# Seven products of the identity, with no reader, behind the transposes of the first unit of an eight-core graph network kernel

**Profiler page.** The page is one execution under the profiler, slowest core; times in us unless marked ns, Lnnn a source line. Parts: engine busy times, 40 slices in busy tenths (PEclk is TensorE's granted clock), DMA queues, the critical chain, the costliest instruction groups (busy, mean ns, idle before and its releaser), DMA issues.

```text
span 332.8 us, 7574 instructions; the slowest of 8 cores (330.0 to 332.8 us)
## 1 busy us (share of the span) xinstructions
PE 321.5 (97%) x2520; PEld 297.6 (89%) x2520; DVE 266.6 (80%) x747; ACT 261.2 (78%) x776; POOL 104.2 (31%) x146
## 2 busy tenths in 40 slices
PE   6789999999999999999999999999999999999994
PEld 6778998999888999998899999999989998999992
DVE  3689999999989899888888998796897875675443
ACT  2384996899968999899975799799889689866552
POOL 2121210110223143304325404433147155762430
PEclk9599999999999999999999999999999999999998
DMA  7977000000000000000000000000000000000122
GB/s 174 308 240 236 1 2 0 3 2 1 0 3 1 2 1 2 2 2 2 0 2 0 4 0 2 2 0 4 2 0 3 0 3 2 1 2 0 65 95 97
DMA packets 5509, 10.52 MB, mean 32 GB/s; under 512 B 736, under 2 KB 864, under 8 KB 5472
## 3 DMA queue, kind: packets, MB, share of 16 engines
q1 hardware_dynamic: 5472, 10.04, 9.6%
HBM read 7.94 MB, written 2.10 MB: 30 GB/s over the span
## 4 chain that ended last, share of the span: by engine, by line
PE 84%; ACT 6%; DVE 4%; issue 3%; DMA 1%; POOL 1%; POOLq 0%; ACTq 0%; DVEq 0%
PE bank L406 17%; PE bank L408 16%; PE bank L407 16%; PE bank L417 11%; PE bank L604 4%; PE bank L524 3%; PE bank L626 3%; PE bank L639 2%; PE bank L559 2%; PE bank L689 2%; PE bank L676 2%; PE bank L621 1%; DMA x<-in_x 1%; PE bank L589 1%; PE bank L590 1%
## 5 line engine op out<-in xcount | busy, mean ns | idle before, releaser
L1308 POOL TENSOR_TENSOR page<-page,stat 128x512 f32<-128x512 f32 x32 | 34.1, 1069 | 83.4 <-DVE stat L1157 46.7
L417 PE MATMUL bank<-ident,page 128*128 128x128 f32 x336 | 49.8, 276 | 0.6 <-DVE page L1026 0.4
L406 PE MATMUL bank<-page_f32r,mlp_w_hi 128*128 128x256 f32 x128 | 39.4, 308 | 4.1 <-DVE mlp_w_lo L962 2.4
L417 PEld LDWEIGHTS bank<-ident,page 128*128 128x128 f32 x336 | 38.9, 142 | 3.9 <-DVE page L1026 0.8
L408 PE MATMUL bank<-page_f32r,mlp_w_lo 128*128 128x256 f32 x128 | 37.2, 291 | 0.0
L407 PE MATMUL bank<-page_f32r,mlp_w_hi 128*128 128x256 f32 x128 | 37.2, 291 | 0.0
L1281 POOL TENSOR_TENSOR stat<-stat,eps_t 128x2 f32<-128x2 f32 x32 | 8.4, 263 | 73.6 <-DVE stat L1021 73.5
L406 PEld LDWEIGHTS bank<-page_f32r,mlp_w_hi 128*128 128x128 f32 x128 | 25.4, 199 | 5.4 <-DVE page_f32r L1042 4.1
L1026 DVE TENSOR_SCALAR page<-x,stat 128x256 f32<-128x256 f32 x64 | 23.6, 412 | 6.2 <-POOL stat L1283 6.0
L1017 DVE BATCH_NORM_STATS2 stat<-x 128x6 f32<-128x256 f32 x64 | 23.8, 414 | 4.4 <-DMA x<-in_x 4.2
L406 PE MATMUL bank<-fc_w_hi,page_f32r 128*128 128x512 f32 x64 | 25.8, 402 | 0.0
(11 more groups left out here) (206 smaller groups left out, 1125.0 us busy)
## 6 DMA issues: line engine op xcount, KB each, us to landing
x<-in_x SPq DMA_DIRECT2D x8, 256.0 KB, 10.4
out<-x SPq DMA_DIRECT2D x8, 256.0 KB, 2.1
page<-in_w_mlp SPq DMA_DIRECT2D x4, 256.0 KB, 6.0
page<-in_w_fc SPq DMA_DIRECT2D x4, 256.0 KB, 7.8
fc_a<-in_a_fc SPq DMA_DIRECT2D x1, 512.0 KB, 8.9
rows<-in_rows SPq DMA_DIRECT2D x1, 512.0 KB, 10.8
page<-in_w_hand SPq DMA_DIRECT2D x1, 256.0 KB, 8.7
page<-in_w_l1T SPq DMA_DIRECT2D x1, 256.0 KB, 12.0
```

Source lines behind the costliest of these rows:

```text
L406: nc.tensor.matmul(psum, lhs[0], rhs[0], start=start, stop=False)
L417: last = nc.tensor.transpose(psum[:, i * P:(i + 1) * P], s, ident[:, :])
L1308: nc.gpsimd.tensor_tensor(z, z, spread(row_inv(u)[:, g * HEADS:(g + 1) * HEADS]), ALU.mult).then_inc(S[f"b{l}_norm"], 1)
```

**Timings so far.**

| what | value |
|---|---|
| time, median of 3 | 334.26 us |
| the profiled execution: its own time, its span | 334.9 us, 332.8 us |
| spans of its 8 cores | 330.0 to 332.8 us |
| TensorE, VectorE, ScalarE, GpSimd busy | 97%, 80%, 78%, 31% |
| TensorE's share of the chain that ended last | 84% |
| granted clock from 12 to 13 us, cores 0 to 7 | 0.50, 1.00, 0.50, 0.50, 0.50, 0.50, 1.00, 0.50 |
| TensorE busy from 22 to 40 us, cores 0 to 7 | 18.00, 17.53, 18.00, 18.00, 18.00, 18.00, 17.58, 18.00 us |

**Computes.**

```python
h = jnp.maximum(_layernorm(x, axis=-1), 0.0)
out = relu(matmul(h, mlp1_w) + mlp1_b)      # mlp1_w is 256 x 512
# ... attention without a mask, mlp2, attention with the mask; then layers 1, 2 and 3
x = x + out
```

**Change tried.**

`warm` gets a third length of 7 products and is called once more, between `xt(0)` and `m1(0, 0)`. All products of `warm` now write to the bank of `m1(0, 0)` rather than to bank 7.

```diff
                     pe.wait_ge(ident_ready, 2)
-                    for _ in range((8, 4)[k]):
-                        nc.tensor.matmul(banks[7][:, 0:P], ident[:, :], ident[:, :], start=True, stop=True)
+                    for _ in range((8, 4, 7)[k]):
+                        nc.tensor.matmul(bank("m1", 0, 0)[:, 0:P], ident[:, :], ident[:, :], start=True, stop=True)
...
-                warm(0, 0); warm(0, 1); xt(0); m1(0, 0); m1(0, 1); xt(1); m1(1, 0); m1(1, 1); h1(0, 0); h1(0, 1); h1(1, 0); s1(0); xt(2); h1(1, 1)
+                warm(0, 0); warm(0, 1); xt(0); warm(0, 2); m1(0, 0); m1(0, 1); xt(1); m1(1, 0); m1(1, 1); h1(0, 0); h1(0, 1); h1(1, 0); s1(0); xt(2); h1(1, 1)
```

**Forecast.** TensorE was taken to bound the kernel. Core 7 would lose 1.5 us, but core 1 stays at 331.5 against core 7's 332.8, so 334.26 - 1.3 = 333.0 us, between 332.2 and 334.1.

**Effect.** Run time stayed within half a per cent, down by 0.15%.

| | before | changed |
|---|---|---|
| time, median of 21 | 334.33 us | 333.82 us |
| ratio, changed to before | | 0.9985, 95% interval 0.9978 to 0.9991 |
| profiled execution: its time, its span | 334.9, 332.8 us | 334.3, 332.2 us |
| products of TensorE, and busy time on the slowest core | 2520, 321.5 us | 2534, 322.0 us |

The kernel got faster by 0.51 us, clear of the noise and less than half of the forecast 1.3 us. The ratios, and the medians and means further down, leave out executions in which the cores of a die ran at a lower clock throughout.

What follows compares the result with a forecast made beforehand.

Steps and rivals of the forecast that it cites:

- the forecast 1.3 us: Fall of the slowest core's time, from core 7's 332.8 us to core 1's 331.5 us, which nothing shortens.
- seven products cost 3.0 us: In TensorE's idle 2.18 us after unit 0's transposes: seven at 0.43 us each, ending at about 10.7 us.
- the direct delay is 0 to 0.1 us: At unit 0's first weight products: three fit in at full clock before the second weight chunk at 11.17 us.
- unit 0's products save about 2.2 us at full clock: On core 7, 21 weight products take about 2.4 us, not 4.65; 2.0 us expected to reach unit 1's products.
- much of this lasts to the end: After unit 1 on core 7, TensorE is almost never idle; some is lost on late weights, leaving 1.5 us off.
- its strongest one to no gain: At unit 1's split, a 1.7 us gap drops the clock, moving the half-clock stretch onto unit 1's products: 334.3 us.
- the slowest core can't fall below the 331.5 us: Core 1 kept its clock before and still took 331.5 us against core 7's 332.8; nothing of it gets shorter.
- the forecast path: Filling unit 0's gap keeps TensorE's clock, takes 1.5 us off core 7, and lowers the slowest core by 1.3 us.
- The chance of 0.74 for more than 0.2%: For the whole kernel's time: faster by over 0.2% got 0.74, within 0.2% got 0.21, slower got 0.05.

**Why the prediction was right in direction and wrong in cause.**

The main cause of the measured gain is not the clock. The seven products lengthen TensorE's program by 28 instructions, which moves its last instruction load out of the last store. With 28 instructions that only wait, and no product, the kernel took 333.7 us, against 333.8 us for the changed kernel and 334.3 us for the old one on the same chip. With the seven products in the gap of unit 1 only, where the clock fell in unit 0's products as it did before the change, the ratio was 0.9977 (0.9966 to 0.9988). With the bank changed and no instruction added it was 1.0005.

The traces show where that comes from. The end, from the start of TensorE's last group of four products, took 5.1 to 5.3 us on 10 of 16 profiled cores with TensorE's old program length (the kernel before and the one with only the bank changed), and 4.3 to 4.4 us on the other six and on all 64 of the eight profiles with a longer one. On these ten cores an instruction load of 0.9 to 1.3 us was still running when the store's packets began, and the store landed 2.8 to 3.1 us after its issue instead of 2.0 to 2.1. On the other six the load was over at least 1.3 us before the store's first packet, or began after its last. On all ten the store's last packet ended 1.0 us after the load did (0.99 to 1.02 us), with single packets of 2 KB one behind the other. So the store's end follows the load's. That it does so because a part of the store stands behind the load on one DMA engine is a reading of these packets, and wasn't tried by itself.

Shown is that the end shortens when the program grows by these 28 instructions, and that this alone gives the change's time within 0.1 us. The intervals of the pair on that chip each hold 1, so the share of the clock in the kernel's time, near zero, is known to some 0.2% only; with the one odd execution of each left out, to about 0.2 us.

Where the clock's part went, in the stretch from unit 0's first weight product to unit 2's first transpose, from the traces (cores with late data left out, and three with the 28 waits, whose first weight product came 0.3 us late):

| clock in that stretch | it takes |
|---|---|
| never falls | 17.7 us |
| 3.4 us at half clock in unit 0's products | 18.7 us |
| 6.8 us at half clock in unit 0's products | 19.3 to 19.7 us |
| 3.4 us at half clock in unit 1's products | 19.2 us |

In unit 0's stretch TensorE waits for split weights and VectorE anyway, and a half-clock stretch hides partly behind that, at 1.0 us; in unit 1's it runs without a break, and the same stretch costs 1.5 us. So the change replaces 18.7 or 19.6 by 19.2 on most cores. The mean start of unit 2's first transpose was 28.67 us in 16 profiled cores of the old order and 28.71 us in 16 of the changed one.

The executions that were only timed say more. A core's mean granted clock tells its stretch: 0.985 to 0.989 where a profile shows 6.8 us at half clock, 0.991 to 0.995 where it shows 3.4 us, 0.997 and above where it shows none. In 63 executions of the kernel before, on three chips, 31% of the cores had 6.8 us, 62% had 3.4 us and 7% had none; in 31 of the changed kernel it was 0%, 65% and 35%. So the clock did pay on the average core: on the chip with the 28 waits it took 331.2 us before, 331.0 us with the waits and 330.8 us with the change, which is at the edge of the noise. But the time is that of the slowest of eight cores, and in 94% of the executions of the changed kernel that core had a stretch at half clock.

Step by step:

- That seven products cost 3.0 us, the mean price of the first warm-up. They took 1.73 us. The first warm-up starts at half pace: 24 instructions in 5.15 us there, 14 in 1.73 us here. The view gives a granted clock of 1.00 for those first microseconds, and the pace is that of 0.50: the pace decides. (The 3.0 us behind the transposes' end at 7.83 us would also end at 10.8 us, not at 10.7.) The Trainium skill, "TensorE: Matmul & The Clock Gate", in its part on the HAM clock gate, says that the array's default state is the throttled one and that activity releases it; the traces agree, with 0.21 us an instruction at first and 0.12 us later.
- That the direct delay is 0 to 0.1 us. Right, though the products are shorter than was summed: with or without the seven it is 6.35 us from unit 0's first weight product to unit 1's, wherever the clock stays up, and the first of these starts at 9.64 us before and 9.67 us after, in the mean of the eight cores.
- That unit 0's products save about 2.2 us at full clock, of which 2.0 reach unit 1. Near, for a core like core 7: 2.8 us in place of 4.65 us saves 1.9, and unit 1's first weight product comes 6.35 us behind unit 0's instead of 8.2. On the cores with 3.4 us at half clock, twice as many, it was 7.3 us before, so only 1.0 us was to be had.
- That much of this lasts to the end. This step failed. On seven of eight profiled cores the clock fell behind the gap of 1.75 us at unit 1, the way that the prediction named as its strongest one to no gain. With seven products in that gap, too, no core fell, and the ratio went from 0.9985 to 0.9957. Nine products in the first gap changed nothing. The Trainium skill, "TensorE: Matmul & The Clock Gate", under HAM oscillation, warns against idle gaps in TensorE's work, longer ones than this; here a gap of 1.75 us stands ahead of the fall on these seven cores, and the measurement decides.
- That the slowest core can't fall below the 331.5 us of a core that had kept its clock, as nothing of it gets shorter. The number was near: the slowest core's mean over 20 executions was 331.6 us, against 332.4 us over 22 of the kernel before on another chip. The reason was wrong, since the end got shorter on the cores where the load lay in the store, this one among them. And the sum began at 332.8 us, the slowest core of a single execution, 0.4 us above that mean; half the distance to the forecast 1.3 us lies there.
- The time, 333.82 us, lies between the 332.2 and 334.1 us that were given. With the forecast path failed and another cause in its place, that is luck.
- The chance of 0.74 for more than 0.2% went to the wrong side: the gain is 0.15%, though clear of zero.

**What to carry to other kernels.**

A gap filled keeps the clock only until the next gap, on most cores: before pricing a warm-up, list all idle stretches of TensorE in the start, and compare what a half-clock stretch costs in each, since it is cheap where the engine waits anyway and dear where it runs without a break. Compare a small change's two traces at the end as well as where it acts: find a marker behind which all cores take the same time, here 298.06 us, and see on which side of it the difference lies. A kernel that ends with a store can gain or lose most of a microsecond by the length of an instruction stream alone, and a run with as many idle instructions tells that apart.

**What the runs showed of the hardware.**

- The place of an instruction load matters when it meets a transfer that the end waits for. On the ten cores where the load lay in the last store, it began 1.9 to 2.3 us ahead of the store's last packet. With 28 more instructions of TensorE it began 7 to 10 us ahead, with 56 more 11 us. The Trainium skill, "Runtime: NRT & Kernel Launch", in Instruction fetch mechanics, says that each engine's instructions are refilled in blocks of 16 KiB by a DMA queue of its own, and that crossing a block is mostly hidden. The page of the profile agrees on the size, with 21 packets and 0.34 MB on that queue. On the cost the traces differ: 0.7 to 1.0 us at the end of 10 of 16 cores, and the measurement decides.
- A half-clock stretch lasts 3.4 us or twice that, and begins at other times from core to core in one execution: 8.8 to 12.0 us before the change. The same gap brings it on one core and not on its neighbour, so one core's trace says little, and the spans of all cores over many executions are the thing to read. At a clock kept, cores still differ by up to 2.0 us between unit 0's first weight product and unit 2's first transpose through late loads.
- With the clock kept and the loads reordered the kernel took 0.9936 of its time before. Reordering the loads without the clock gave nothing beyond the change.
